# A four-layer graph network on one core: 56 more list fetches in the first part, a one-head layer computed column by column, and another order of loads in the sync queue

### What does this kernel compute?

```python
x = _layernorm(x + _L0_gnn_ref(x, src, dst, ...))            # relu((x + neighbours) @ W1 + b1) @ W2 + b2, batch norm
x = _layernorm(x + _L1_gnn_ref(x, edge_index, ...))          # _gat with 4 heads, layer norm, relu, _gat with 1 head
x = _layernorm(x + _L2_gnn_ref(x, edge_index, ...))          # _gat with 4 heads, relu
x = _layernorm(x + _L3_gnn_ref(x, edge_index, ...))          # _gat with 4 heads

def _gat(x, src, dst, W, a_src, a_dst, b, heads, ch, concat):
    h = (x @ W).reshape(n, heads, ch)
    e = leaky_relu((h * a_src).sum(-1)[src] + (h * a_dst).sum(-1)[dst])
    w = exp(e - segment_max(e, dst)[dst])
    alpha = w / segment_sum(w, dst)[dst]
    return segment_sum(h[src] * alpha[:, :, None], dst).reshape(n, heads * ch) + b
```

### What does the change do?

The last group of the first part fetches 56 lists more, so that 176 are left to the second part. For the layer with one head, a new function multiplies and adds in one instruction per column of 256 numbers, with the weight as the scalar of the instruction; it adds the residual with the first of them. The steps at which own rows are loaded are at least 6 after the last unit of the layer before (5 before), and within the last layer at most 7 after the unit that had the buffer (5 before). In SyncE's queue the residuals of a step come ahead of its loads.

```diff
-def load_steps(units, lead, to_free, to_rows):
+def load_steps(units, lead, to_free, to_sent, to_rows):
...
                 if v.before:
-                    step = max(step, v.before.s + to_free)
+                    step = max(step, v.before.s + (min(to_sent, v.s - v.before.s) if v.before.t == 4 else to_free))
...
             def fetched(g):
-                return 2 * max(0, g - MINE_TO - 3)
+                return 2 * max(0, g - MINE_TO - 3) + (56 if g == G - 1 else 0)
...
+        TO_ROWS, TO_SENT = 6, 7
...
-        load_at = load_steps(units, 3, TO_PRODUCT, TO_PRODUCT)
+        load_at = load_steps(units, 3, TO_PRODUCT, TO_SENT, TO_ROWS)
...
+                        for v in residual_at.get(s, []):
+                            load_residual(v)
                         for v in load_at.get(s, []):
                             load(v)
-                        for v in residual_at.get(s, []):
-                            load_residual(v)
...
+                    def gathered_single(v):
+
+                        w = weight[v.w % 2]
+                        weights(v)
+                        x = res[v.r % RES]
+                        at_least(e, f"res_in{v.r % RES}", 16 * (v.r // RES + 1))
+                        for j in range(NB):
+                            o = own[v.b][:, j, 0:C]
+                            ins = stt(out=o, in0=o, scalar=w[:, j:j + 1], in1=x[:, j, :], op0=ALU.mult, op1=ALU.add)
+                            if j < NB - 1:
+                                go(ins)
+                        done(ins, "res_used")
+                        e.wait_ge(sem("res_used"), v.r + 1)
+                        settle()
+                        for k in range(v.levels):
+                            x = got[(v.job + k) % GOT]
+                            for j in range(NB):
+                                o = own[v.b][:, j, 0:C]
+                                at = (k + 1) * NB + j
+                                ins = stt(out=o, in0=x[:, j, 0:C], scalar=w[:, at:at + 1], in1=o, op0=ALU.mult, op1=ALU.add)
+                                if j < NB - 1:
+                                    go(ins)
+                            done(ins, "got_used")
+                            e.wait_ge(sem("got_used"), v.job + k + 1)
+                            settle()
...
+                        elif HEADS[v.t] == 1:
+                            gathered_single(v)
+                            return
                         else:
                             gathered(v)
```

More of the change, by code:

```diff
@@ L1240, in weigh, with weights @@
                                 top[:, 0:n].unsqueeze(1).to_broadcast([P, v.levels + 1, n]), ALU.subtract), "weighed")
-                    def gathered(v):
+                    def weights(v):
                         H = HEADS[v.t]
@@ L1263, in gathered @@
                                 total[:, 0:n].unsqueeze(1).to_broadcast([P, v.levels + 1, n]), ALU.mult))
+                    def gathered_single(v):
[22 more added lines that the diff above has]
+                            settle()
+                    def gathered(v):
+                        H = HEADS[v.t]
+                        n = H * NB
+                        w = weight[v.w % 2]
+                        weights(v)
                         o = own[v.b][:, :, 0:C]
```

### What does the profiler show before the change?

How to read it: one execution, slowest core, us unless ns; L and a number is a source line. 1 busy time by engine, 2 the same in 40 slices (tenths; PEclk the granted TensorE clock), 3 DMA queues, 4 the chain that set the end, 5 groups by cost and what they waited for, 6 DMA issues and landing times.

```text
span 5027.4 us, 54264 instructions
## 1 busy us (share of the span) xinstructions
PE 3593.6 (71%) x18056; PEld 2977.8 (59%) x18056; DVE 3208.1 (64%) x5976; ACT 2412.3 (48%) x5027; POOL 3222.3 (64%) x2666
## 2 busy tenths in 40 slices
PE   4999999889998795567568676777855767243351
PEld 4888888767887674456457554556644655133231
DVE  5876523223333983496696796894966987846764
ACT  1333333223332674477468554565654565442443
POOL 3226776877772877384783684864556735876887
PEclk9999999989999898789789888889977888676675
DMA  3233335555543885556464795776785775465553
GB/s 118 103 122 102 102 102 134 145 134 148 149 154 116 301 304 151 144 177 143 121 198 137 211 306 149 225 270 160 274 236 140 214 281 124 170 186 98 169 144 108
DMA packets 293699, 850.95 MB, mean 169 GB/s; under 512 B 61472, under 2 KB 171206, under 8 KB 238886
## 3 DMA queue, kind: packets, MB, share of 16 engines
q1 hardware_dynamic: 158278, 550.97, 29.7%
q0 software_dynamic: 129088, 292.36, 26.5%
q10 hardware_dynamic: 6048, 4.07, 0.3%
HBM read 520.08 MB, written 327.12 MB: 169 GB/s over the span
## 4 chain that ended last, share of the span: by engine, by line
POOL 25%; DVE 19%; PE 11%; issue 9%; DMA 3%; ACT 2%; POOLq 0%; SPq 0%; ACTq 0%; DVEq 0%
POOL f_got L1122 9%; POOL f_lists_buf L1143 6%; PE f_psum L1487 5%; POOL out L1133 4%; PE f_psum L1475 4%; DVE f_stats L1309 4%; POOL out L1137 3%; DVE f_got L1268 3%; DVE f_own L1271 3%; DVE f_own L1265 2%; POOL f_lists_buf L1122 2%; PE f_psum L1464 1%; DVE f_own L1298 1%; DMA f_res<-fast_x 1%; DVE f_own L1296 1%
## 5 line engine op out<-in xcount | busy, mean ns | idle before, releaser
L1122 POOL DMA_INDIRECT f_got<-fast_rows,f_pos x936 | 1142.6, 1221 | 568.8 <-issue 281.8
L1475 PE MATMUL f_psum<-f_WG,f_xTs 128*128 128x264 f32 x2944 | 816.4, 410 | 309.5 <-ACT f_xTs L1412 258.7
L1487 PE MATMUL f_psum<-f_WG,f_xTs 128*128 128x256 f32 x2496 | 683.6, 407 | 286.7 <-ACT f_xTs L1412 191.2
L1475 PEld LDWEIGHTS f_psum<-f_WG,f_xTs 128*128 128x128 f32 x2944 | 534.4, 202 | 452.1 <-ACT f_xTs L1412 276.9
L926 PE MATMUL f_psum<-f_xT,f_W 128*128 128x256 f32 x3136 | 723.2, 385 | 1.3 <-ACT f_xT L868 1.3
L936 PE MATMUL f_psum<-f_W,f_hid 128*128 128x256 f32 x3136 | 710.8, 380 | 8.3 <-DVE f_z L784 8.3
L1487 PEld LDWEIGHTS f_psum<-f_WG,f_xTs 128*128 128x128 f32 x2496 | 457.6, 204 | 397.8 <-ACT f_xTs L1412 205.1
L936 PEld LDWEIGHTS f_psum<-f_W,f_hid 128*128 128x128 f32 x3136 | 597.5, 191 | 89.9 <-issue 8.6
L926 PEld LDWEIGHTS f_psum<-f_xT,f_W 128*128 128x128 f32 x3136 | 591.1, 194 | 76.4 <-ACT f_xT L868 1.7
L509 POOL DMA_INDIRECT f_xg<-x,f_perm x392 | 393.2, 1003 | 347.9 <-PE f_psum L917 201.4
L784 DVE COPY f_z<-f_psum 128x512 f32<-128x512 f32 x196 | 134.1, 689 | 692.5 <-PE f_psum L936 688.8
(11 more groups left out here) (250 smaller groups left out, 5946.2 us busy)
## 6 DMA issues: line engine op xcount, KB each, us to landing
f_res<-fast_x SPq DMA_DIRECT2D x118, 1024.0 KB, 10.0
fast_rows<-f_row SPq DMA_DIRECT2D x92, 1056.0 KB, 5.5
f_own<-fast_rows SPq DMA_DIRECT2D x92, 1056.0 KB, 8.3
fast_x<-f_own SPq DMA_DIRECT2D x69, 1024.0 KB, 5.4
fast_x<-f_xg SPq DMA_DIRECT2D x49, 1024.0 KB, 6.2
fast_h<-f_z SPq DMA_DIRECT2D x49, 1024.0 KB, 4.3
f_iso<-fast_h SPq DMA_DIRECT2D x26, 1024.0 KB, 10.4
f_own<-fast_h SPq DMA_DIRECT2D x23, 1024.0 KB, 9.3
```

The source lines that it names most:

```text
L1122: landed(e.indirect_dma_start(got[n % GOT][:, j, :], None, rows_dram[v.t], by_index(pos[k][:, col:col + 1])), f"got_in{n % GOT}")
L1475: e.matmul(p[:, i * 512:i * 512 + RW], xT[n % 3][:, k, i * P:(i + 1) * P], WG[v.t + 1][:, k, :], start=(k == 0), stop=False)
L1487: e.matmul(p[:, at:at + C], xT[n % 3][:, k, i * P:(i + 1) * P], w, start=(k == 0), stop=False)
```

### What were the times without the change?

| | |
|---|---|
| median of 3 executions | 5030.9 us (5027.58 to 5032.73) |
| the profiled execution | 5029.2 us, span 5027.4 us |
| mean granted TensorE clock | 0.863 |
| busy over the span | PE 71%, DVE 64%, ACT 48%, POOL 64% |
| the chain that ended last | POOL 25%, DVE 19%, PE 11%, issue 9% |
| 1945 to 2025 us (80 us) | PE 18.49, DVE 0.69, ACT 12.75, POOL 56.25 us busy |
| 2790 to 3500 us (710 us, layer t=2 in the main) | PE 499.44, DVE 559.56, ACT 409.31, POOL 455.22 us busy |
| 4200 to 5027 us (827 us, layer t=4) | PE 316.40, DVE 560.74, ACT 347.54, POOL 604.20 us busy |

### What did the forecast say?

It took GpSimd's list fetches to bound the second part's start, VectorE to be busiest in layer t=2 and GpSimd to bound the last layer: 5031 - 75 (lists) - 50 (fused instructions) - 10 (queue) = 4896 us, range 4845 to 4950.

### What happened to the run time?

Faster: a run takes 2.3% less time than it did.

The changed kernel takes 4916.2 us in the median of four executions (4901.41 to 4925.33); the kernel before takes 5030.96 us in the same runs. The ratio is 0.9765, with a 95% interval of 0.9751 to 0.978: 115 us less. The profiled execution of the changed kernel took 4925.33 us, with a span of 4923.6 us.

The account below looks back on a forecast made before the run.

Parts of the forecast that it names:

- nearly the whole wait goes: Start of the second part: VectorE's 79 us wait for lists is won, of which 75 us were expected to last.
- half of the time it saves reaches the end: Layer t=2: 58 multiply-add pairs save 108 us of VectorE, 75 us at 411 ns each without overlap; 50 us counted.
- The queue gives 10 us: SyncE's queue: residuals come earlier and loads no longer stand in front of stores and residuals; 10 us counted.
- the last layer can hardly gain: Last layer: bound by GpSimd, busy for 604 of 827 us beside the 0.3 us between its DMAs.
- The strongest way to a slower kernel: Later loads, behind residuals, land too late, 2 us for each of 92; about 5160 us; chance of slower 0.04.

### Why the time fell, and where the prediction was off

The kernel got 115 us faster for two separate reasons. VectorE's stop at the check of the neighbour lists was cut from 79.4 to 15.8 us, as 56 fetches of GpSimd were moved into an idle end of the first part; alone, this gave 57.8 us. And the one-head layer took less of VectorE's time, 463 in place of 536 us, and less of GpSimd's, 333 in place of 440 us; the fused instructions alone gave 46.9 us. The reordered queue of SyncE gave 5.6 us alone. The three sum to 110 us of the 115 us measured, so they hardly interact.

The prediction was 4896 us, 135 us less than before, in a range of 4845 to 4950 us. The time lies in the range, and the forecast gain is 20 us too large. Step by step:

1. *GpSimd is the bound at the start of the second part, and VectorE's wait for the lists is what can be won.* Right. With the fetches alone moved, the wait fell to 15.9 us and the first load of layer t=1 came at 2009 us, as in the fully changed kernel.
2. *The second part is rid of 98 us of fetches, more than VectorE's 79 us of wait, so nearly the whole wait goes, 75 us.* This is the step that failed: the wait fell by 63.6 us, and the fetches alone gave 57.8 us. I priced the moved fetches at the mean of all 232, 1.75 us. But GpSimd reaches the 172nd fetch at the same time as before (1943.4 and 1943.8 us), and what is gone are the last 56, which had run while VectorE stood still: 1.25 us each and one pause of 4.0 us, 74 us in all. The last fetch was issued 73.2 us earlier (1948.8 in place of 2022.0 us). Then the last lists took 10 us longer to land (13.2 us from the issue, 3.2 us before), which leaves 63 us. With only 28 fetches moved it was the same: the last one 38.2 us earlier, its landing 6.2 us longer, the wait 31.1 us shorter and the kernel 32.7 us faster. The longer landing is not only the work of a pipeline that goes on beside it, as with 28 moved TensorE, VectorE and ScalarE stood still by then and the lists took 9.4 us all the same; its cause stays open. Nor is the second part's later start a term here, for it was made up by the 160th fetch (1920.7 us before, 1921.0 us after). In its profile the kernel with the fetches alone is 61.5 us ahead at the start of layer t=1 and 55.7 us at its end, as that layer took 679 us and not 673 us. It also took 679 us with the queue alone changed, and 673 us with 28 fetches moved, so no run ties this loss to the fetches.
3. *The 56 fetches fit into GpSimd's idle 80.4 us at the end of the first part.* They fit, but only just. Here I used the right price, 1.25 us a fetch. GpSimd's last fetch ends 8.0 us before the second part starts, and this 8 us does not shrink: with 72 fetches moved it was 9.3 us, the second part started 27 us later than before, and the kernel was 11 us slower than with 56. With 56 it set the start already: TensorE stood for 13.4 us at the end of the part, and for 10.8 us before and with 28 moved. The idle time that could be used was about 70 us, not 80.
4. *VectorE is the busiest engine of layer t=2, and half of the time it saves reaches the end.* Right in part. GpSimd was as much occupied as VectorE: its 440 us of busy time in the layer leave out about 0.3 us before each of its 329 DMAs, which makes some 538 us beside VectorE's 536, and I had compared without them. A pair of multiply and add went from 4.57 to 3.26 us, not to 2.71 us: the fused instruction follows its like at 0.407 us, and not at the 0.339 us of the statistics instruction from which I took it. VectorE's busy time in the layer fell by 73 us in place of 108 us. Of these 73 us the kernel with this edit alone gained 46.9 us, 64%, and I had taken half of 108 us less a little. That 50 us was forecast and 46.9 us measured is luck, as two errors cancel.
5. *The queue gives 10 us, and the last layer can hardly gain.* It gave 5.6 us alone, and the last layer went from 896 to 894 us. VectorE's waits for residuals fell from 83 to 46 us in the kernel with this edit alone, and most of that was not on the path. With all three edits they are 71 us, so little of even that is left.
6. *The strongest way to a slower kernel, loads that land too late at 2 us for each of 92.* It did not happen: VectorE's waits for own rows are 34.8 us in the changed kernel, 22.6 us before.

The rival reason for layer t=2 was that GpSimd's DMA instructions no longer stand behind long instructions of VectorE. The effect is real: a gather in this layer lasts 1.30 us before and 0.99 us after. But when the multiplies and adds were cut into columns without fusing them, a gather lasted 1.02 us and the kernel was 73.7 us slower, as VectorE had 57 us more to do in the layer. So this relief does not carry the gain by itself; whether the fused instructions would gain as much without it is not shown. The Trainium skill, page "SBUF — State Buffer", section "Who interferes with whom", says that a VectorE instruction with two inputs in SBUF contends with a GpSimd instruction that reads SBUF. The lengths of the gathers agree with it (1.30 us beside instructions of 2.3 us, 0.99 us beside those of 0.48 us) if a gather, which takes its row numbers from SBUF, counts as one that reads; no run tests that.

The same run gives the price of cutting: eight adds of 256 numbers take 2.77 us where one of 2048 takes 2.29 us. The Trainium skill, page "VectorE: DVE Perf Modes", section "The TRN2 errata — SBUF-src ops pay a fixed extra latency per instruction", gives (N + 151) / 0.96 ns for such an add, by which an estimate at N = 256 is 424 ns; this case's rows show 418 ns. By that estimate eight short adds take longer than one long one, and cutting pays only together with fusing; the runs agree: fused columns 46.9 us faster, unfused ones 73.7 us slower.

What stays open: why the layer became 42 us shorter and not 73 us. GpSimd waits there 85 us in one place for VectorE to free the gather buffers and up to 74 us for the rows of the layer before, but no run tells these apart. The fused function also frees each gather buffer right after its own eight instructions and adds the residual first, where the old one scales all buffers before it frees any; the kernel with unfused columns keeps the old order, so what the new order is worth is not shown. The profiled execution with the fused layer alone had this layer at 618 us, and the changed kernel has it at 633 us; the four executions of each spread over 20 to 24 us, where the first four of the kernel before spread over 5 us. This was not followed.

### What carries over to other kernels?

When work is taken from a queue that an engine waits for, price it by the instructions that run during the wait, and not by the mean of the group: they run undisturbed, and are the cheap ones. Then count how long the last of them takes to land, which can change too. An idle stretch ahead of a barrier has an end that cannot be filled; read how long before the barrier the engine must be done, and stop there. Count the gaps between an engine's DMAs as its time when engines are compared. Price a new instruction by its like in form and operands, as fused ones with a scalar per partition followed each other 20% more slowly than statistics instructions of the same size (0.407 and 0.339 us).

### What did the runs show of the hardware?

- A fused multiply-add of 128x256 f32 with a scalar per partition lasts 479 ns and follows its like after 0.407 us; an add of two tensors of that size lasts 418 ns and follows after 0.347 us. Fused, a column costs 41% less than the two instructions apart (0.69 us).
- The second part starts 8.0 to 9.3 us after the end of GpSimd's last indirect DMA of the first part, when GpSimd is the last to finish. When VectorE is the last, the new part starts 0.5 us after it.
- Undisturbed indirect DMAs of one column of lists start 1.25 us apart (0.94 us and 0.30 us between). After the first 113 of them in the second part GpSimd stood for 3.9 to 8.4 us in all eight kernels, and after 226, in the four kernels that issue 232 there, for another 4.0 us, with nothing in the profile that it waited for.
- From the issue of the last indirect DMA until VectorE goes on it took 3.2 us in the kernel before, 9.4 us with 28 fetches moved and 13.2 us with 56. In the second case the other engines stood still, and the packets of GpSimd's own queue kept the DMA engines busy for 77%, in the first for 15%.
